# A graph network's rows by rank: one-hot products on TensorE and plain stores instead of GpSimd scatters

### Which function is being tuned?

```python
x = _layernorm(x + _L0_gnn_ref(x, edge_weight, src, dst), axis=-1)      # weighted sum of x[src] by dst
x = _layernorm(x + _L1_gnn_ref(x, edge_index, ...), axis=-1)            # attention
x = _layernorm(x + _L2_gnn_ref(x, edge_index, edge_attr_64, ...), axis=-1)  # two-layer network on each edge
x = _layernorm(x + _L3_gnn_ref(x, src, dst, ...), axis=-1)

# in L1: what every edge needs of its source and of its destination
xl = (h @ W_l + b_l).reshape(N, H, C)
xr = (h @ W_r + b_r).reshape(N, H, C)
e = xl[src] + xr[dst]
# in L2, the same need:
m_input = jnp.concatenate([node_states[src], node_states[dst], edge_rel_emb], axis=-1)
h = jax.nn.relu(m_input @ W1 + b1)
```

### What was edited?

The rank table holds each node's rank within its block (`node_lrank`) in place of its target row. DVE makes one-hots of it; TensorE multiplies the normed rows of a block with its one-hot, which gives them turned to columns and in order of rank; DVE copies the seven products of a batch one after the other into `h_by_rank`, each at the offset where its block's ranks begin, so that they overwrite one another's empty tails. The second projection is made from `h_by_rank` and stored by SyncE with one plain DMA for seven blocks. The two projections of a batch are thus made from two different left sides, at two times. In the second stage the normed rows are now written by ACT, which also doubles the states and copies the new ones.

```diff
@@ SyncE
+            def store_by_rank(to, b):
+                first = loaded_values(mybir.EngineType.SP, block_rank, b % NBAT * BT, 1, NPAD - BT * P)[0]
+                sp.wait_ge(projection_read, 2 * turn(1, b) + 2)
+                if b >= 1:
+                    sp.wait_ge(rank_stored, 16 * b)
+                sp.dma_start(to[bass.ds(first, BT * P), :].rearrange("(j k) f -> k j f", k=P),
+                             outs(b)[:, :, D:2 * D]).then_inc(rank_stored, 16)
@@ GpSimd
-            def rank_rows_out(to, b):
...
-                    pool.indirect_dma_start(to, bass.IndirectOffsetOnAxis(node_xr[:, j:j + 1].bitcast(U32), 0),
-                                            outs(b)[:, r, D:2 * D], None).then_inc(rank_scattered[b % 2], 16)
@@ for l, table in enumerate((x, xl_d, a_d, x3_d)):
                 if l in (1, 2):
                     for s in range(2):
                         pool.wait_ge(rows_stored[s], 16 * batches_out(s, l))
+                    pool.wait_ge(by_rank_done, NBAT * l)
...
                 gather_quads(l, table)
-                if l == 0:
-                    pool.wait_ge(zeroed, 16 * 3)
-                    for b in range(NBAT):
-                        rank_rows_out(xr_d, b)
                 if l == 1:
                     chain()
-                    for b in range(4):
+                    for b in range(NBAT):
                         node_rows_in(b)
-                    for b in range(NBAT):
-                        rank_rows_out(b_d, NBAT + b)
-                        if b + 4 < NBAT:
-                            node_rows_in(b + 4)
@@ TensorE
+            def turn_to_ranks(b, base):
+                pe.wait_ge(lrank_sel_ready, b + 1)
+                for r in range(BT):
+                    last = mm(bank[base + r // 4][:, (r % 4) * P:(r % 4 + 1) * P], h_of(b)[:, r, :], lrank_sel[:, b % 2, r, :])
+                last.then_inc(by_rank_done, 1)
+
+            def project_batches(first, base, banks, w, bias, beside):
+                for b in range(first, first + NBAT):
+                    last = b == first + NBAT - 1
+                    pe.wait_ge(norm_ready, b + 1)
+                    pe.wait_ge(xt_copied, b + 1)
+                    if b > first:
+                        pe.wait_ge(by_rank_copied, BT * b)
+                    to_columns(h_of(b), D, base).then_inc(xt_done, 1)
+                    if b > first and not last:
+                        project(1, b - 1, banks, w, bias)
+                    beside(b)
+                    pe.wait_ge(xt_copied, b + 2)
+                    project(0, b, banks, w, bias)
+                    if last:
+                        project(1, b - 1, banks, w, bias)
+                    turn_to_ranks(b, base)
+                pe.wait_ge(by_rank_copied, BT * (first + NBAT))
+                project(1, first + NBAT - 1, banks, w, bias)
@@ VectorE
+            def select_ranks(b):
+                if b % NBAT >= 2:
+                    dve.wait_ge(by_rank_done, b - 1)
+                j = b % NBAT * BT
+                v.tensor_tensor(lrank_sel[:, b % 2], iota_row[:].unsqueeze(1).broadcast_to([P, BT, P]),
+                                node_lrank[:, j:j + BT].unsqueeze(2).broadcast_to([P, BT, P]),
+                                ALU.is_equal).then_inc(lrank_sel_ready, 1)
+
+            def copy_by_rank(b):
+                first = loaded_values(mybir.EngineType.DVE, block_off, b % NBAT * BT, BT, (BT - 1) * P)
+                base = 2 if b < NBAT else 0
+                dve.wait_ge(by_rank_done, b + 1)
+                for r in range(BT):
+                    if r >= 1:
+                        dve.wait_ge(by_rank_copied, BT * b + r)
+                    v.tensor_copy(h_by_rank[:, bass.ds(first[r], P)],
+                                  bank[base + r // 4][:, (r % 4) * P:(r % 4 + 1) * P]).then_inc(by_rank_copied, 1)
@@ VectorE, first stage, in the loop over batches
                     first_states(b - 1)
                     dve.drain()
+                if b + 1 < NBAT:
+                    select_ranks(b + 1)
                 dve.wait_ge(std_ready, b + 1)
...
                 if b + 2 < NBAT:
                     select(b + 2)
+                if b >= 1:
+                    copy_by_rank(b - 1)
@@ VectorE, second stage, in the loop over batches
-                v.scalar_tensor_tensor(out=y7[:], in0=states(b), scalar=2.0, in1=y7[:], op0=ALU.mult, op1=ALU.add)
...
-                layer_norm(h7, y7, NBAT + b)
-                v.tensor_copy(states(b), h7[:])
...
+                norm_stats(y, k)
+                if b + 1 < NBAT:
+                    select_ranks(NBAT + b + 1)
+                if b >= 2:
+                    dve.wait_ge(norm_ready, NBAT + b - 1)
+                norm_shift(NBAT + b, k)
+                if b >= 1:
+                    copy_by_rank(NBAT + b - 1)
```

More of the change, by code:

```diff
@@ L106, in gnn_program @@
         xl_d, a_d, x3_d = (dram(n, (NPAD, D)) for n in ("xl", "a_src", "x3"))
-        xr_d, b_d = (dram(n, (XROWS + NPAD, D)) for n in ("xr_by_rank", "b_by_rank"))
+        xr_d, b_d = (dram(n, (XROWS, D)) for n in ("xr_by_rank", "b_by_rank"))
         lrank_d = dram("local_rank", (NT, P), BF16)
@@ L128, in gnn_program @@
         node_row = sb("node_row", [P, NB], I32)
-        node_xr = sb("node_xr", [P, NB], I32)
+        node_lrank, block_off = sb("node_lrank", [P, NB]), sb("block_off", [1, NB], I32)
         rank0, offs = sb("rank0", [1, NT], I32), sb("offs", [1, NT], I32)
@@ L166, in gnn_program @@
         out_2 = work[:, 0:BT * 2 * D].rearrange("p (b f) -> p b f", f=2 * D)
+        h_odd = work[:, BT * 2 * D:BT * 3 * D].rearrange("p (b f) -> p b f", f=D)
+        lrank_sel = g[:, 2 * BT:, :].rearrange("p (s r) n -> p s r n", r=BT)
         wins = g[:, 0:2 * BT, :].rearrange("p (s r) f -> p s r f", r=BT)
@@ L201, in gnn_program, with h_of @@
         sums_y = (y7, nt7)
+        h_by_rank = nt7[:].rearrange("p r n -> p (r n)")
+        doubles = (y7, x7)
+        def h_of(b):
+            return (h7, h_odd)[b % 2]
         def sel_of(at):
@@ L256, in gnn_program @@
         tail0_i = sb("tail0_i", [TP, 2, CH], I32)
-        xr0_i = sb("xr0_i", [NB, P], I32)
         sums_h = (h7, ht7)
@@ L289, in gnn_program @@
         rdr_in, first_blocks = sem("rdr_in"), sem("first_blocks")
-        pair_done, pair_read = sem("pair_done"), sem("pair_read")
+        projected, projection_read = sem("projected"), sem("projection_read")
+        lrank_sel_ready, by_rank_done, by_rank_copied, doubled = (
+            sem(n) for n in ("lrank_sel_ready", "by_rank_done", "by_rank_copied", "doubled"))
         sel_ready, flips_done, rows_copied, sums_done, sums_read = (
@@ L307, in gnn_program @@
             sem(n) for n in ("tails_in", "last_tails_in", "heads_in", "chain_pe", "chain_dve", "chain_act", "chain_out"))
-        node_rows, node_rows_read = [sem(f"node_rows{s}") for s in range(SUMS_RING)], sem("node_rows_read")
+        node_rows = [sem(f"node_rows{s}") for s in range(SUMS_RING)]
         var_ready, std_ready = sem("var_ready"), sem("std_ready")
@@ L314, in gnn_program @@
         rel_cleared = sem("rel_cleared")
-        rows_stored, rank_scattered = ([sem(f"{n}{s}") for s in range(2)] for n in ("rows_stored", "rank_scattered"))
+        rows_stored, rank_stored = [sem(f"rows_stored{s}") for s in range(2)], sem("rank_stored")
         state_kept, state_stored = sem("state_kept"), sem("state_stored")
@@ L388, in outs, with turn @@
             return (out7, out_2)[b % 2]
+        def turn(half, b):
+            n = b % NBAT
+            first, second = (0, 2, 4, 6, 8, 10, 11), (1, 3, 5, 7, 9, 12, 13)
+            return b // NBAT * 2 * NBAT + (first, second)[half][n]
         def batches_out(s, layers):
@@ L501, in load_windows @@
                 return stage
-            sp.wait_ge(z_done, NBAT + 1)
-            sp.dma_start(lrow_i, bcast(last_row, TP)).then_inc(lrow_in, 16)
+            def store_by_rank(to, b):
[5 more added lines that the diff above has]
+                             outs(b)[:, :, D:2 * D]).then_inc(rank_stored, 16)
+            sp.wait_ge(zeroed, 16 * 3)
+            for b in range(NBAT):
+                if b == NBAT - 1:
+                    sp.wait_ge(projected, 2 * turn(0, b) + 2)
+                    sp.dma_start(lrow_i, bcast(last_row, TP)).then_inc(lrow_in, 16)
+                store_by_rank(xr_d, b)
+            sp.wait_ge(rank_stored, 16 * NBAT)
             for s in range(2):
-                sp.wait_ge(rank_scattered[s], 16 * BT * batches_out(s, 1))
                 sp.wait_ge(rows_stored[s], 16 * batches_out(s, 1))
@@ L511, in _ @@
             sp.dma_start(part_d[0:NT, :].rearrange("(c p) f -> p c f", p=TP), heads).then_inc(chain_out, 16)
+            for b in range(NBAT, 2 * NBAT):
+                store_by_rank(b_d, b)
+            sp.wait_ge(rank_stored, 16 * 2 * NBAT)
             for s in range(2):
-                sp.wait_ge(rank_scattered[s], 16 * BT * batches_out(s, 2))
```

(130 more changed lines are left out.)

1 line of the change is left out of this document (removed).

### Where does the old version spend its time?

One profiled execution on the slowest core, in us unless ns is written; L12 is line 12 of the kernel. 1 busy time (PEld: TensorE's weight loads), 2 busy tenths in 40 slices (PEclk: granted clock), 3 DMA queues, 4 the chain that ended last, 5 costly groups with the idle time before them and its releaser, 6 DMA issues.

```text
span 4504.1 us, 52998 instructions
## 1 busy us (share of the span) xinstructions
PE 2979.6 (66%) x17147; PEld 2437.3 (54%) x17150; DVE 2519.4 (56%) x4988; ACT 969.3 (22%) x2133; POOL 3230.5 (72%) x3332
## 2 busy tenths in 40 slices
PE   3655555556788888887478888888845554555455
PEld 3444444445666766665367777777734433344344
DVE  7766666665666666665645555555573333333338
ACT  0100000014333333332112222222251111111126
POOL 7777777756777777775777777777717777777762
PEclk8555555558999999999589999999965555555567
DMA  4252212225777777774266666666522121212122
GB/s 109 53 173 53 53 53 53 53 59 141 192 194 194 193 195 192 196 193 126 76 172 154 155 154 158 157 154 154 135 73 53 52 53 52 52 52 53 52 57 70
DMA packets 601182, 514.22 MB, mean 114 GB/s; under 512 B 99694, under 2 KB 532781, under 8 KB 600910
## 3 DMA queue, kind: packets, MB, share of 16 engines
q0 software_dynamic: 105248, 216.15, 19.5%
q10 hardware_dynamic: 210704, 154.61, 12.7%
q1 hardware_dynamic: 284958, 140.08, 11.6%
HBM read 410.93 MB, written 91.26 MB: 111 GB/s over the span
## 4 chain that ended last, share of the span: by engine, by line
POOL 50%; issue 16%; PE 4%; DVE 3%; DMA 3%; ACT 2%; SPq 0%; POOLq 0%; DVEq 0%; ACTq 0%
POOL g L583 24%; POOL nodes L583 15%; POOL work L583 8%; PE bank L691 4%; DMA g<-a_src,srct 1%; POOL acc L615 1%; POOL b_by_rank L633 1%; POOL xr_by_rank L633 1%; PE bank L696 1%; DMA nodes<-a_src,srct 1%; ACT nodes L1180 1%; ACT nt L1180 0%; SPq L479 0%; ACT nodes L1359 0%; DVE z_mix L2159 0%
## 5 line engine op out<-in xcount | busy, mean ns | idle before, releaser
L1505 DVE TENSOR_TENSOR acc<-bank,acc 128x512 f32 x588 | 404.8, 688 | 975.4 <-PE bank L691 939.1
L691 PEld LDWEIGHTS bank<-quads,work 128*128 128x128 f32 x3920 | 582.2, 222 | 319.3 <-issue 319.2
L691 PE MATMUL bank<-quads,work 128*128 128x128 f32 x3920 | 623.3, 310 | 185.6 <-DMA work<-x,srct 144.8
L1101 ACT COPY bank<-zeros 128x384 f32<-128x384 f32 x588 | 283.3, 483 | 1725.0 <-DVE acc L1505 1683.6
L691 PE MATMUL bank<-quads,g 128*128 128x128 f32 x1568 | 409.1, 435 | 347.3 <-DMA g<-x,srct 274.3
L691 PEld LDWEIGHTS bank<-quads,g 128*128 128x128 f32 x1568 | 345.4, 321 | 395.8 <-issue 386.4
L583 POOL DMA_INDIRECT g<-x,srct x392 | 379.2, 967 | 172.9 <-issue 119.2
L583 POOL DMA_INDIRECT g<-xl,srct x392 | 381.5, 973 | 119.6 <-issue 119.6
L583 POOL DMA_INDIRECT g<-a_src,srct x392 | 380.4, 970 | 119.5 <-issue 114.4
L583 POOL DMA_INDIRECT nodes<-a_src,srct x390 | 378.2, 970 | 118.9 <-issue 115.9
L583 POOL DMA_INDIRECT nodes<-xl,srct x390 | 378.0, 969 | 118.9 <-issue 118.9
(11 more groups left out here) (377 smaller groups left out, 5832.7 us busy)
## 6 DMA issues: line engine op xcount, KB each, us to landing
partial<-acc ACTq DMA_DIRECT2D x196, 288.0 KB
work<-local_rank ACTq DMA_DIRECT2D x392, 128.0 KB
work<-xr_by_rank SPq DMA_DIRECT2D x784, 64.0 KB
work<-b_by_rank SPq DMA_DIRECT2D x784, 64.0 KB
work<-in_rel_t ACTq DMA_DIRECT2D x196, 128.0 KB
g<-acc SPq DMA_DIRECT2D x126, 64.0 KB, 1.8
g<-in_x,srct POOLq DMA_INDIRECT x392
scan_penalties<-work SPq DMA_DIRECT2D x14, 448.0 KB, 6.8
```

The costliest lines, as they stand in the source:

```text
L691: return nc.tensor.matmul(to, lhsT, rhs, start=start, stop=stop, skip_group_check=True)
L1101: nc.scalar.copy(partial_bank(l, i)[:, P:QE].rearrange("p (t e) -> p t e", e=P), zeros[:, 0:P].unsqueeze(1).broadcast_to([P, TQ - 1, P])). ...
L1505: v.tensor_tensor(window, partial_bank(l, q)[:, :], window, ALU.add).then_inc(partial_copied, 1)
```

### What were the times without the change?

| | |
|---|---|
| time, median of 3 runs (lowest to highest) | 4494.66 us (4492.0 to 4497.0) |
| the profiled execution's own time | 4505.87 us |
| its span | 4504.1 us |
| busy share of PE, DVE, ACT, POOL | 66%, 56%, 22%, 72% |
| POOL's share of the chain that ended last | 50%, "issue" a further 16% |
| scatters by line L633 | 98, median 0.97 us each |
| first node stage | DVE's first add at 1001.44 us, layer 1's first gather at 1089.58 us |
| second node stage | first gather of sums at 2134.73 us, layer 2's first gather at 2267.82 us |
| one batch of the second stage (starts of L1883 at 2170.42 and 2184.16 us) | 13.7 us |
| granted TensorE clock, 1020 to 1050 and 2190 to 2230 us | 0.94 and 0.63 of full speed |

### What was predicted before the run?

The prediction took the start of GpSimd's gathers of layers 1 and 2 to bound the kernel. It summed 4494.7 + 22 - 13 + 1 to about 4505 us, 8 times in 10 between 4480 and 4524 us.

### Faster or slower?

About level: a run takes 0.32% more time than it did.

The changed kernel takes 4508.47 us (median of 10 runs, 4502.45 to 4514.01) against 4494.14 us before (median of 10): 14.3 us or 0.32% slower, ratio 1.0032 with a 95% interval of 1.0022 to 1.0042. The profiled execution took 4517.31 us, its span is 4515.6 us. Such a single execution can lie some us off its kernel's median (the profiled one of before took 4505.87 us, 11.7 us above its median), so the spans of two profiles are compared here only stage by stage.

The account below looks back on a forecast made before the run.

Parts of the forecast that it names:

- Removing the scatters gives at most about 10 us in the first stage: First stage: last scatter starts at 1088.2 us, other engines done at 1077.8 us, so removal gains at most about 10 us.
- A loop through TensorE and DVE sets a batch of the first stage, 15 to 17 us instead of 8.5, and the first gather comes 22 us later: First stage: TensorE about 11 us plus DVE about 5.5 us a batch; first gather near 1112 us, 22 us later.
- The second stage ends 13 us earlier, 15 us a batch: Second stage: 15 us a batch against 13.7 before; layer 2's first gather near 2255 us instead of 2267.8, 13 us earlier.
- Later rows by rank and DVE's tables hide in the gather ring: After the first gathers start: later rows by rank and DVE's tables run hidden behind the gathers, with no cost summed.
- A slightly longer table step costs 1 us: Table step: it gets slightly longer, which costs 1 us.
- The other side of the forecast: Both stages: TensorE's clock stays high, ACT and DVE overlap better; 13 us batches, about 4476 us; over 0.2% faster: 0.22.

### Why was the prediction right in its direction and short in one term?

**The main cause.** The kernel got 14.3 us slower because the rows by rank now pass through a loop between TensorE and DVE that runs one batch at a time: TensorE begins a batch with its flips (the normed rows turned to columns) only when DVE has copied the batch before by rank, and DVE writes the next one-hots, and behind them makes the scale and the copies, only when TensorE has made the product that turns the batch to ranks. With the same instructions in another order, the one-hots written behind the copies by rank, the kernel took 4484.8 us, 23.7 us less than the change as it was made; with the turning product made ahead of the other products it took 4483.3 us. In both a typical batch of the first stage fell from 18 to about 13.5 or 14 us. With the turn, the one-hots and the copies left out of the first stage it took 4461.6 us. In the change as it was made the seven adds of the first stage, one per batch, stretch over 95.8 us instead of 52.3 us, against the 12.1 us by which the scatters had held that stage back. The same added work in another order thus leaves the kernel 9 to 11 us faster than before, at 0.9982 and 0.9977 of its time; the order in which it was put made it slower.

**"Removing the scatters gives at most about 10 us in the first stage": near, a little low.** The kernel before with all scatters left out began layer 1's gathers 12.1 us earlier in the stage.

**"A loop through TensorE and DVE sets a batch of the first stage, 15 to 17 us instead of 8.5, and the first gather comes 22 us later": the mechanism right, the 22 us too small.** The first gather came 31.4 us later. Once the loop turned, a batch took 17.3 to 19.1 us. TensorE's part was 10.2 to 11.5 us, near the 11 us estimated. DVE's part was mis-sized: 7.2 to 7.6 us and not 5.5. Beside the one-hots (1.1 us) and the copies (2.8 us) the scale took 1.4 us, the select 0.7 us, and 1.1 us went by with no instruction busy before the first copy; the chain of waits puts 1.0 us of that at the line that loads the seven offsets into registers (no run took it away by itself). Yet the first two batches were shorter, 8.1 and 15.8 us, so that the mean of the six distances, 16.0 us, lies in the forecast's range: here one error made up for another. The forecast does not say how it came from a batch to its gather at 1112 us; seven batches of 16 us from the first add would give 1113. If that was the way, what it lacked is the end of the stage: from the last batch's first add to the gather it is 23.8 us and not one batch. Most of that end is not of the loop's making: it is 19.6 us in the changed kernel without the turn, one-hots and copies of this stage, and 25.1 us in the kernel before without its scatters.

**"The second stage ends 13 us earlier, 15 us a batch": right.** From the first gather of sums to layer 2's first gather it took 120.0 us instead of 133.1; batches took 14.1 to 15.4 us, the last one 12.8 us. The kernel before without scatters took 116.7 us there, so its scatters had held the stage by 16.4 us: in the trace of before the last two of seven batches took 15.3 and 18.9 us instead of 13.7 us, with DVE waiting for gathers that stood behind scatters and ACT for scatters to land, and ten scatters followed the last products. The new loop is slower than the old batches, yet most of what the scatters had cost is gained.

**"Later rows by rank and DVE's tables hide in the gather ring": right.** Layer 1's sweep with its chain of sums took 1045.6 us after 1045.1 us, though DVE began its tables at 1127.7 us and not at 1077.8 us.

**"A slightly longer table step costs 1 us": not seen.** DVE's first add of the first stage came at 1001.3 us after 1001.4 us. In the profiles of the four experiments it came between 997.2 and 1000.1 us, so single profiles can't show 1 us here.

**The sum.** Forecast were +22 - 13 + 1 = +10 us, 4505 us; measured +14.3 us. The profiles' stages give +31.6 + 0.5 - 13.1 = +19.0 us. The rest of the span, from layer 2's gathers to the end, was 2236.3 us in the one profile of before and 2229.1 us after; but in the four experiments, whose code is the same there, it was 2225.2 to 2227.9 us, so it is that profile of before that is long there, and the few us between 19.0 and 14.3 are not explained further. They also make the forecast's total look better than its terms: the stages missed it by 9 us, the total by 4 us, and that is luck.

**The other side of the forecast,** batches of 13 us in both stages by good overlap and about 4476 us, did not come by itself; the two reordered kernels show that most of it was an order of instructions away: 13.5 to 14 us for a typical batch of the first stage, 12.8 to 13.9 us in the second once the first batch is through, and 4483 to 4485 us.

### What carries over to other kernels?

When a step is taken off a busy engine and spread over two others, look for the round trip it makes between them: if each waits for the other's last instruction of a batch, the batch takes the sum of both parts, and neither engine looks full: here 10.2 to 10.5 us of TensorE and 7.2 to 7.6 us of DVE made 17.8 us. Put between the two waits only what the other engine needs, with everything else in front or behind; here moving one instruction, the write of the one-hots, turned a loss of 14 us into a gain of 9. And ask first how much of the removed work stood in the way: leaving out 98 scatters, 124 us of GpSimd's time, made the kernel before only 28 us faster.

### What did the runs show of the hardware?

- Before the seven copies at offsets held in registers, DVE mostly showed 1.1 us without a busy instruction in the first stage (once 0.5 us) and up to 1.9 us in the second (2230.19 us in the changed kernel's timeline); each copy then took 0.29 us and followed the one before by 0.42 us, since each waits for it.
- In the changed kernel the seven flips of a batch took 1.73 us after TensorE had been idle 7.2 us. With the turn made early they took 0.95 us after 3.0 us idle; with the one-hots written late, 0.95 us after 3.1 us and, a batch later, 1.73 us after 3.4 us. From 1020 to 1100 us the granted clock was 0.76 of full speed in the changed kernel and 0.86 in both reordered ones, so the idle time costs a second time. The Trainium skill, "TensorE: Matmul & The Clock Gate", section "What's actually happening", says that the engine has two clock levels, 1.2 and 2.4 GHz, set by how busy it has lately been. The trace agrees: in one batch of the changed kernel seven flips took 1.73 us where the granted clock was 0.50, and seven of the same shape 0.93 us where it was 1.00 (1062.3 and 1068.1 us).
- The scatters of the kernel before were 0.97 us each on GpSimd, and their data landed 2.3 us after issue in the median. The Trainium skill, "Perfetto Trace Analysis", section "DMA Instruction — SWDGE (GPSIMD)", says that the profiler ends such an instruction when its descriptors are written, not when the data has moved. The trace agrees: 0.97 us against 2.3 us.
